# Values by halves of the queries, the causal mask added by VectorE with the row maximum, and a new order of the work

### Which function is being tuned?

```python
B, T, HID = 16, 512, 256;  NH, NKV, D = 8, 4, 128
q, k = rope(h @ Wq), rope(h @ Wk);  v = h @ Wv        # two query heads share one key/value head
attn = jnp.einsum('bhtd,bhsd->bhts', q, k) / sqrt(D)
attn = jnp.where(causal, -jnp.inf, attn)
attn = jax.nn.softmax(attn, axis=-1)
out = jnp.einsum('bhts,bhsd->bhtd', attn, v)
out = out.transpose(0, 2, 1, 3).reshape(b, t, NH * D) @ Wo
x = x + layernorm(out)                               # then the experts
```

### What does the change do?

The mask matmul of each score tile goes. VectorE adds the negated mask to the negated scores (scores times -1.0, plus `minus_mask`), writes the sum to `probs` and keeps its minimum over the row, which is the negated maximum; a memset of one column stands after the wait. The exponential reads `probs` with scale -1.0, and the score bank is released by the row maximum. `values`, the split of its result and `out_projection` work on two query tiles of both heads at a time, tiles 2 and 3 first, where before they worked on all four tiles of one head. The lists of all four computing engines are put in a new order.

```diff
+HALF_TILE = (2, 0)
 PIECE0 = tuple(sum(len(u) for u in UNITS[:n]) for n in range(NU))
+HALF_PIECES = (PIECE0[4], PIECES)
...
-        ident_bf = sb("ident_bf", [P, P], BF16)
-        causal_bf = sb("causal_bf", [P, P], BF16)
+        minus_mask = sb("minus_mask", [P, T])
+        after_wait = sb("after_wait", [P, NU])
...
+        def by_head(bank):
+            return bank[:].rearrange("p (h t) -> p h t", h=2)
+        def half_of(turned, part, k):
+            return turned[:, part, :, HALF_TILE[k] * P:(HALF_TILE[k] + 2) * P]
...
-                wait_if_any(pe, exp_ready, g - 1)
+                wait_if_any(pe, max_ready, g - 1)
                 bank = s_ps[(p * NU + u) % 2]
                 for h, i, c0 in UNITS[u]:
                     keys = (i + 1) * P
                     for n, (a, c) in enumerate(PASSES):
-                        pe.matmul(bank[:, c0:c0 + keys], kq[:, p % 2, 1 + h, a, i * P:(i + 1) * P],
-                                  kq[:, p % 2, 0, c, 0:keys], start=(n == 0), stop=False)
-                    mm = pe.matmul(bank[:, c0 + i * P:c0 + keys], ident_bf[:], causal_bf[:], start=False, stop=True)
+                        mm = pe.matmul(bank[:, c0:c0 + keys], kq[:, p % 2, 1 + h, a, i * P:(i + 1) * P],
+                                       kq[:, p % 2, 0, c, 0:keys], start=(n == 0), stop=(n == 2))
...
-            def values(b, p, h):
-                n = b * NH + 2 * p + h
+            def values(b, p, k):
+                n = b * NH + 2 * p + k
                 pair = b * NP + p
-                pe.wait_ge(pT_lo, (pair + 1) * PIECES - 1 + h)
+                first_tile = HALF_TILE[k]
+                pe.wait_ge(pT_lo, pair * PIECES + HALF_PIECES[k])
                 if p == 0:
                     pe.wait_ge(ring_free, ring_base(b) + RING_V + NT)
                 wait_if_any(pe, oT_lo, n)
-                for j in range(NT):
+                last_key = first_tile + 1
+                for j in range(last_key + 1):
+                    q0 = max(j - first_tile, 0) * P
                     for m, (a, c) in enumerate(PASSES):
-                        mm = pe.matmul(o_ps[:, j * P:T], v_s[:, a, j, p * D:(p + 1) * D], pT[:, c, h, j, j * P:T],
-                                       start=(j == 0 and m == 0), stop=(j == NT - 1 and m == 2))
+                        mm = pe.matmul(by_head(o_ps)[:, :, q0:2 * P], v_s[:, a, j, p * D:(p + 1) * D],
+                                       pT[:, c, :, j, first_tile * P + q0:(first_tile + 2) * P],
+                                       start=(j == 0 and m == 0), stop=(j == last_key and m == 2))
...
-            def out_projection(b, p, h):
-                n = b * NH + 2 * p + h
+            def out_projection(b, p, k):
+                n = b * NH + 2 * p + k
                 pe.wait_ge(oT_lo, n + 1)
-                if p == 0 and h == 0:
+                if p == 0 and k == 0:
                     wait_if_any(pe, yn_ready, b)
-                for i in range(NT):
-                    for m, (a, c) in enumerate(PASSES):
-                        mm = pe.matmul(y_ps[i // 2][:, (i % 2) * C:(i % 2 + 1) * C],
-                                       oT[:, a, h, i * P:(i + 1) * P], wo_s[:, c, 2 * p + h, :],
-                                       start=(p == 0 and h == 0 and m == 0 and i % 2 == 0),
-                                       stop=(p == NP - 1 and h == 1 and m == 2), skip_group_check=True)
+                for i in range(HALF_TILE[k], HALF_TILE[k] + 2):
+                    for h in range(2):
+                        for m, (a, c) in enumerate(PASSES):
+                            mm = pe.matmul(y_ps[i // 2][:, (i % 2) * C:(i % 2 + 1) * C],
+                                           oT[:, a, h, i * P:(i + 1) * P], wo_s[:, c, 2 * p + h, :],
+                                           start=(p == 0 and h == 0 and m == 0 and i % 2 == 0),
+                                           stop=(p == NP - 1 and h == 1 and m == 2), skip_group_check=True)
...
                     if before:
                         transposes(pb, pp, 3)
                     project(0)
                     scores(b, p, 1)
+                    project(1)
                     if before:
                         transposes(pb, pp, 4)
-                    project(1)
-                    if before:
                         values(pb, pp, 0)
                     scores(b, p, 2)
                     transposes(b, p, 0)
                     project(2)
                     if before:
                         values(pb, pp, 1)
+                    transposes(b, p, 1)
                     scores(b, p, 3)
-                    transposes(b, p, 1)
                     project_values(0)
                     if before:
                         out_projection(pb, pp, 0)
                     if p == 3 and not first:
-                        out_projection(pb, pp, 1)
                         transpose_xn2(b - 1, ring_base(b) + router, RING_START + router)
                     project_values(1)
+                    transposes(b, p, 2)
                     scores(b, p, 4)
                     if p == 2 and not last:
                         transpose_xn(b + 1, ring_unit(b, RING_XT)[0], lambda k: ring_unit(0, RING_XT + k)[1])
-                    transposes(b, p, 2)
                     project_values(2)
-                    if before and (p < 3 or first):
+                    if before:
                         out_projection(pb, pp, 1)
                     project_values(3)
...
-                    ex = act.activation(probs[:, u, c0:c0 + keys], s_ps[(p * NU + u) % 2][:, c0:c0 + keys], ACT.Exp,
+                    ex = act.activation(probs[:, u, c0:c0 + keys], probs[:, u, c0:c0 + keys], ACT.Exp, scale=-1.0,
                                         bias=neg_max[:, u, n:n + 1], accum_out=row_sum[:, u, n:n + 1])
...
-                if u < 2:
-                    wait_if_any(act, o_full, (b * NP + p) * 2 - 1 + u)
+                if u in (0, 2):
+                    wait_if_any(act, o_full, (b * NP + p) * 2 - 1 + u // 2)
...
-                high_part(oT[:, HI, h, :], o_ps[:]).then_inc(oT_hi, 1)
+                high_part(half_of(oT, HI, k), by_head(o_ps)).then_inc(oT_hi, 1)
...
                     if before:
                         pT_high(pb, pp, 3)
                     exponentials(b, p, 0)
-                    if before:
-                        pT_high(pb, pp, 4)
+                    normalise(b, p, 0)
                     exponentials(b, p, 1)
-                    normalise(b, p, 0)
+                    normalise(b, p, 1)
                     if p == 2 and not last:
                         ln_apply(b + 1, (0,))
                     if before:
-                        oT_high(pb, pp, 0)
+                        pT_high(pb, pp, 4)
                     if p == 2 and not last:
                         ln_apply(b + 1, (1,))
+                    if before:
+                        oT_high(pb, pp, 0)
+                    kq_next(0)
                     if p == 3 and not first:
                         x2_apply(b - 1, (0, 1))
-                    normalise(b, p, 1)
+                    pT_high(b, p, 0)
                     exponentials(b, p, 2)
-                    kq_next(0)
+                    if p == 1 and not first:
+                        y_apply(b - 1, (0, 1))
                     if p == 3 and not first:
                         x2_apply(b - 1, (2, 3))
-                    pT_high(b, p, 0)
-                    if p == 1 and not first:
-                        y_apply(b - 1, (0, 1))
                     if before:
                         oT_high(pb, pp, 1)
+                    normalise(b, p, 2)
+                    if p == 1 and not first:
+                        y_apply(b - 1, (2, 3))
                     if p == 2 and not last:
                         ln_apply(b + 1, (2, 3))
-                    if p == 1 and not first:
-                        y_apply(b - 1, (2, 3))
-                    normalise(b, p, 2)
                     pT_high(b, p, 1)
+                    kq_next(1)
                     exponentials(b, p, 3)
-                    kq_next(1)
+                    v_next(0)
+                    pT_high(b, p, 2)
                     normalise(b, p, 3)
-                    v_next(0)
                     v_next(1)
                     if p == 2 and not last:
                         for k in range(KC):
                             xT_high(b + 1, ring_unit(b, RING_XT + k)[0], k, ring[(RING_START + RING_XT + k) % 2])
-                    pT_high(b, p, 2)
                     exponentials(b, p, 4)
...
             def row_max(b, p, u):
                 g = b * (NP * NU) + p * NU + u
                 dve.wait_ge(scores_ready, g + 1)
+                dve.memset(after_wait[:, u:u + 1], 0.0)
                 for n, (h, i, c0) in enumerate(UNITS[u]):
-                    mx = dve.tensor_reduce(neg_max[:, u, n:n + 1], s_ps[(p * NU + u) % 2][:, c0:c0 + (i + 1) * P],
```

(88 more changed lines are left out.)

### What did one profiled run look like?

One profiled execution on the slowest core, in us unless ns is written; L12 is line 12 of the kernel. 1 busy time (PEld: TensorE's weight loads), 2 busy tenths in 40 slices (PEclk: granted clock), 3 DMA queues, 4 the chain that ended last, 5 costly groups with the idle time before them and its releaser, 6 DMA issues. The chain is left out here.

```text
span 2445.4 us, 46810 instructions
## 1 busy us (share of the span) xinstructions
PE 2253.8 (92%) x13826; PEld 1932.1 (79%) x13827; DVE 1430.2 (58%) x3456; ACT 1444.1 (59%) x3613; POOL 944.8 (39%) x987
## 2 busy tenths in 40 slices
PE   5779999999999999999999859699999999899996
PEld 4668888888888888888888747588878888788885
DVE  5457777677677767776766637433334444356664
ACT  4557777777777777777777733333345555444443
POOL 3234444444444444444443300666400000166673
PEclk9889999999999999999999979999999999999998
DMA  5632222222222222222222221644233333345553
GB/s 158 218 114 74 54 59 64 73 56 56 69 73 56 56 73 59 58 59 74 54 56 61 52 89 35 207 159 148 82 100 103 103 103 103 115 126 144 136 154 76
DMA packets 180645, 226.45 MB, mean 93 GB/s; under 512 B 20081, under 2 KB 141426, under 8 KB 180594
## 3 DMA queue, kind: packets, MB, share of 16 engines
q1 hardware_dynamic: 157554, 175.45, 25.5%
q0 software_dynamic: 23040, 50.35, 7.9%
HBM read 89.93 MB, written 85.46 MB: 72 GB/s over the span
## 5 line engine op out<-in xcount | busy, mean ns | idle before, releaser
L871 POOL TENSOR_TENSOR kq<-roped,kq 128x512 fp32r<-128x512 f32 x192 | 247.4, 1289 | 383.3 <-ACT kq L491 383.3
L985 PE MATMUL sh_h_ps<-sh_xT,shared_w_split 128*128 128x512 f32 x1536 | 381.5, 399 | 6.3 <-DVE sh_xT L1043 6.0
L865 POOL TENSOR_TENSOR roped<-rope_c,wq_in 128x512 f32<-128x512 f32 x192 | 248.0, 1292 | 279.2 <-DMA wq_in<-rope_s 228.3
L343 PE MATMUL s_ps<-kq 128*128 128x512 f32 (+3 forms) x1536 | 328.7, 337 | 28.0 <-POOL kq L871 28.0
L985 PEld LDWEIGHTS sh_h_ps<-sh_xT,shared_w_split 128*128 128x128 f32 x1536 | 286.5, 192 | 68.2 <-issue 6.7
L659 DVE TENSOR_TENSOR pT<-t_ps,pT 128x512 fp32r<-128x512 f32 (+3 forms) x512 | 230.5, 481 | 152.5 <-ACT pT L491 151.5
L498 ACT ACTIVATE probs<-s_ps,neg_max 128x512 f32<-128x512 f32 (+3 forms) x512 | 268.3, 533 | 85.9 <-DVE neg_max L665 83.4
L369 PEld LDWEIGHTS o_ps<-pT,v_split 128*128 128x128 f32 x1536 | 245.2, 190 | 53.1 <-DVE pT L659 17.3
L343 PEld LDWEIGHTS s_ps<-kq 128*128 128x128 f32 x1536 | 240.0, 193 | 52.5 <-issue 37.2
L369 PE MATMUL o_ps<-pT,v_split 128*128 128x512 f32 (+3 forms) x1536 | 269.4, 324 | 4.4 <-DVE pT L659 2.4
L491 ACT ACTIVATE pT<-t_ps 128x512 fp32r<-128x512 f32 (+3 forms) x512 | 202.0, 435 | 110.5 <-PE t_ps L355 108.9
(11 more groups left out here) (158 smaller groups left out, 3810.2 us busy)
## 6 DMA issues: line engine op xcount, KB each, us to landing
wq_in<-rope_s SPq DMA_DIRECT2D x384, 128.0 KB, 2.4
expert_rows<-filler SPq DMA_DIRECT2D x136, 128.0 KB, 1.9
e_x<-expert_rows SPq DMA_DIRECT2D x136, 128.0 KB, 2.0
expert_results<-e_y SPq DMA_DIRECT2D x136, 128.0 KB, 1.7
x_in<-_attn_hidden_states_dram SPq DMA_DIRECT2D x16, 512.0 KB, 3.9
x_res<-_attn_hidden_states_dram SPq DMA_DIRECT2D x16, 512.0 KB, 5.5
out_dram<-yn SPq DMA_DIRECT2D x16, 512.0 KB, 3.5
xn<-wkv_in SPq DMA_DIRECT2D x16, 512.0 KB, 3.5
```

Source lines behind the costliest of these rows:

```text
L343: pe.matmul(bank[:, c0:c0 + keys], kq[:, p % 2, 1 + h, a, i * P:(i + 1) * P], kq[:, p % 2, 0, c, 0:keys], start=(n == 0), stop=False)
L865: pool.tensor_tensor(roped[:, r, :], rope_c[:, r, :], rope_swapped[:, r, :], ALU.add).then_inc(rope_sum, 1)
L871: pool.tensor_tensor(kq[:, parity, j, LO, :], roped[:, r, :], kq[:, parity, j, HI, :].bitcast(F32), ALU.subtract).then_inc(kq_lo, 1)
L985: mm = pe.matmul(bank[:], w[:, a, k, m * P:(m + 1) * P], xT[:, c, k, :], start=(n == 0), stop=(n == 3 * KC - 1))
```

### What were the times without the change?

| what | us |
|---|---|
| time, median of three | 2447.46 |
| the profiled execution: its time / its span | 2446.93 / 2445.4 |
| TensorE matmuls busy | 2253.8 (92%) |
| VectorE busy | 1430.2 (58%) |
| ScalarE busy | 1444.1 (59%) |
| GpSimd busy | 944.8 (39%) |

### Did it help?

The edit cost 2.8% of the run time.

The changed kernel takes 2516.07 us (median of four runs, 2515.14 to 2518.37) beside 2447.18 us for the kernel before; the ratio is 1.0278 with a 95% interval of [1.0265, 1.0291]. The forecast was 2410 us. The profiled execution has a span of 2513.8 us. Nearly all of the difference lies in the attention: the last matmul of its output projection starts at 1484.1 us of the trace instead of 1415.4, 68.7 us later.

The account below looks back on a forecast made before the run. The prediction took TensorE to bound the kernel during attention. From 2447 us it subtracted 26 (masks) and 14 (values), about 2407, gave a few us back for busier VectorE and ScalarE: 2410 us, 8 times in 10 between 2380 and 2445.

Parts of the forecast that it names:

- TensorE sets the pace, so what it no longer issues should come off the time.: Attention, 300 to 1350 us: TensorE, busy 1022.7 of 1050 us, sets the time if VectorE and ScalarE stay below it.
- 26 us for the masks: Score tiles: 512 mask matmuls removed at 0.05 us each, 0.4 us in each of 64 pairs, 26 us in all.
- 14 us for the values: Values matmuls: six 128-column passes fewer a pair, about 0.3 us, 19 us in all, 14 after loss on wider ones.
- The combined operation at about 500 ns.: VectorE's row maximum: the 481 ns reduction becomes an addition with a reduction that also writes, expected at about 500 ns.
- 0.4 was put: VectorE in each pair: five small memsets were expected to add about 0.4 us.
- That should keep TensorE's idle share where it is.: TensorE in attention: score bank freed sooner, first-half values not waiting for the last unit; idle share unchanged, perhaps lower.
- Values by halves: 18 matmuls for 24, to gain 14 us.: Values in each pair: same columns in 18 matmuls instead of 24, none narrower than 256 columns, gaining 14 us.
- The clock.: TensorE from 300 to 1350 us: the granted clock was read as 1.00.
- The way to the slower side: VectorE: combined operation at half the reduction's pace, its in-order waits hold TensorE, some 2500 us; slower overall had chance 0.12.
- Its 95%: VectorE in the attention stage: with the half-pace operation and its memsets it would come near 95% of the stage.
- the 230 us of the whole span: VectorE: time added if the combined operation ran at half the pace of the reduction, 230 us.

### Why was the prediction wrong?

**The main cause.** The change makes the kernel 2.8% slower because its new order of the lists leaves TensorE waiting, and the granted clock falls behind the waits. With the mask on VectorE and the values by halves, but the old lists, the kernel took 2456.98 us, ratio 1.0046, against 1.0278 with the new ones, some 57 us. The order does this together with the mask on VectorE: with the new lists and the halves kept and only the mask given back to TensorE, the kernel took 2473.21 us, ratio 1.0110. In the old order, with the values by heads, the same move of the mask cost nothing (2445.08 us, ratio 0.9996).

The new lists bunch TensorE's waits into a few of 1.2 to 2.5 us in each batch, and behind them the granted clock fell to the lower level 20 times between 300 and 1350 us (the stage, below), 68 us together; the kernel before has no such dip there. With repeated matmuls put just ahead of the longest waits, and nothing else changed, the dips fell to 5 and the time from 2516 to 2487 us, which is over half of what the order costs. Five dips were still left. By the slots of the pairs (from a pair's first score matmul to that of the next) the clock is about two thirds, an estimate: without a dip the four slots of the new order add up to 86.1 us, the mean batch took 88.6, and in the old order a batch took 85.0 without a dip and 85.2 in the mean. The other third, 1.1 us a batch, is a longer chain between the engines: the slots of pairs 1 and 2 take 20.7 and 21.0 us where the clock is full, against 18.5 and 19.7 in the old order, while pairs 0 and 3 gained, 22.3 and 22.1 against 24.1 and 22.8.

One link of that chain was followed: the bank of transposed probabilities, full at 613.9 us of the trace, was emptied only behind a reciprocal that VectorE had put behind 3.1 us of other work. Taking that unit earlier gave 0.8% back (2493 us), but the slot of pair 1 without a dip stayed at 20.6 us: the wait moved on to the next link.

The steps of the prediction in turn:

1. *"TensorE sets the pace, so what it no longer issues should come off the time."* This is the step that failed first, and it failed without the new order too. TensorE was busy 97% of the stage, and it was still not what set the time. With the mask matmuls left out and nothing in their place, 2.2 us of work went from a batch of 83.9 us, and the batch became 0.5 us shorter; the ratio was 0.9959. The rest turned into waits of TensorE: for the one bank of transposed probabilities (7.7 us in the stage before, 18.2 with the masks left out), for the normalised probabilities (4.9 us) and for the normalised rows of the batch before (4.7 us, then 10.0). Each engine works its own list in order and that bank passes from TensorE to ScalarE to VectorE and back, so the loop through all of them was about as long as TensorE's list. At 97% the two could not be told apart by busy shares; the few waits that were there (23 for `t_ps`, 24 for `kq`) showed that the loop already touched.
2. *The sizes of what is removed: 26 us for the masks, 14 us for the values.* The work is real, and larger: 2.0 us a batch or 32 us over the 16 batches for the masks moved to VectorE, and 1.7 us a batch or 27 us for the values by halves. The sizes were not the fault.
3. *The combined operation at about 500 ns.* It took 487 ns in the mean, plus 83 ns for the read of its accumulator, which the prediction left out; a memset took 59 ns, so five a pair are 0.3 us where 0.4 was put. The exponential went from 533 to 558 ns by reading SBUF, but the read of its sum fell from 207 to 190 ns, so the two together grew by 8 ns only. With the masks left out the kernel gained 0.41%; with the mask on VectorE alone it took 2445.08 us, the same as before (0.04%).
4. *"That should keep TensorE's idle share where it is."* This was the second failed step, and the dearer one. The wait rose from 2.2 to 8.6 us a batch. It was read from what the new lists allow (values that no longer wait for the last unit, a bank that comes free sooner) and not from what now stands in front of what. The prediction gave no time to the order at all, and the order was worth 57 us.
5. *Values by halves: 18 matmuls for 24, to gain 14 us.* Added to the mask on VectorE in the old order they cost 0.5% instead of giving 0.6% (1.0046 against 0.9996). The waits of the transposes for the low part rose from 20.9 us in the stage to 48.5. That the uneven halves, 12 matmuls and then 6, shift the time at which the others get their input is a likely reason; it was not tried by itself.
6. *The clock.* The prediction read 1.00 in the stage and took it as given, but in this kernel it changes with where TensorE's waits lie. With the mask given back to TensorE the changed kernel had 3 dips and took 2473 us instead of 2516, though TensorE had 512 matmuls more. That run also made the operations of VectorE and ScalarE shorter, so it doesn't show by itself whether the matmuls or the shorter waits (1.6 us at most, instead of 2.5) kept the clock up.
7. *The way to the slower side* named a combined operation at half pace. It wasn't so (487 ns against 481), and that its 2500 us lies near the measured time was luck. Its 95% was wrong as well: it put the 230 us of the whole span into the stage. The stage holds 12.5 of the 16 batches, so 180 us, and with 20 us of memsets VectorE would have been busy 942 of 1050 us, 90%.

The shares: masks left out -0.41%, what VectorE and ScalarE do in their place +0.37%, values by halves +0.50%, order +2.32%, together +2.78%. They hold for this sequence alone, since the parts act on each other: with the old mask the new order and the halves together cost 1.10%, and moving the mask to VectorE after that costs the other 1.68%.

What stays open is what the new order costs with the values by heads, which no run has, why the halves cost time in the old order, and which placement in pair 1 ends the chain; of the waits that took over (for the normalised rows, 26.1 us, and for `o_ps`, 13.7 us) none was taken away.

The Trainium skill, in "Perfetto Trace Analysis", section "Matmul Optimizations", says that the matmul engine scales its power with its use, and that matmuls should therefore run back to back. The runs here agree: 20 dips with bunched waits, 5 with matmuls ahead of the same waits. The same page, section "Optimizing Scalar/DVE Operations", speaks of ScalarE and VectorE that are not saturated and yet cause bubbles on other engines; that is this kernel, where they were busy 764 and 724 of 1050 us and TensorE waited for them.

### What carries over to other kernels?

A TensorE that is 97% busy can still be held by a loop of equal length through the other engines. Before counting removed matmuls as gained time, follow each single-buffered bank once around and ask what each engine does between getting it full and passing it on; leaving the work out without replacement is a cheap test: here it gave 0.5 us for 2.2 us of work. When lists are reordered, look at the longest single wait on TensorE and not only at the sum: here several waits of over a microsecond in a batch cost clock as well, and more matmuls in their place made the kernel faster.

### What did the runs show of the hardware?

- The granted clock fell to half within stretches in which TensorE was about 90% busy: in the changed kernel 91.1 us of 100 between 300 and 400 us, with a mean clock of 0.98, and 89.9 us between 400 and 500 us, with 0.95. No wait in the whole stage was longer than 2.5 us. The sum of the waits doesn't tell it: with 7.2 us of wait in a batch of 85.2, in many short pieces (the changed kernel with its old lists), there were 3 dips in 1050 us; with 7.4 us in 87.3, in fewer and longer pieces (the new lists with one unit taken earlier), 17. Of the single waits 25 were over 1 us in the first of these kernels, 55 in the second and 59 in the changed one (20 dips). The count alone isn't a rule either: with the old mask there were 24 and 3 dips, with the waits filled 12 and 5.
- In the changed kernel the dips come at fixed places of the loop: in each batch of the stage at the start of pair 0, behind the wait of 1.38 us, and in 8 of 12 batches once more in pair 1. A dip lengthened a slot by 1.3 to 1.6 us.
- A VectorE addition with a reduction that reads PSUM and SBUF and writes 128x512 float32 to SBUF took 687 ns, where the plain reduction of the same tile, which reads PSUM alone, took 684 ns; the read of its accumulator is an instruction of its own of 83 ns.
- The exponential of 128x512 took 688 ns out of PSUM (the kernel before) and 724 ns out of SBUF (the changed kernel); the read of its sum behind it took 207 and 190 ns.
